# Two gathers without loops, expert weights on SyncE's queue, and an ELU whose minus one travels with beta

## The chip, the cores and the metric

The kernel runs on one core of one Trainium2 chip. The metric is the device time of one execution in microseconds (us); the kernel before took 5639.15 us, the median of three executions (5635.93 to 5641.06).

## The reference

A graph of 6250 nodes with 256 features and 206250 weighted edges goes through four steps, each added to `x`:

```python
x = x + segment_sum(edge_weight * (layernorm(x) @ W.T)[dst], src)         # L0 gnn
x = x + moe0(layernorm(x))      # 6 experts, 2 of them per node, three layers, softmax router
x = x + elu(attention_mean)     # L1 gnn: two heads, e = exp(-leaky(score)), sum(e*h[dst])/sum(e)
y = layernorm(x) + moe1(layernorm(x))   # 16 experts, 2 per node, two layers
x = x + (y - mean(y)) / sqrt(var(y) + eps) * gamma + beta
```

`elu(m)` is `m` above zero and `exp(m) - 1` below, which is `max(m, 0) + min(exp(m), 1) - 1`. What follows it, `layernorm(x)`, takes each row's mean away, so a constant added to a row of `x` does not reach it.

## The kernel before, in words

`X` is the node table in SBUF, 49 tiles of 128 rows (and one for padding). The program is a chain of stages with a barrier after each; every engine has its own instruction stream, and semaphores order them.

- `sort_and_project` (0 to 982 us) sorts the edges by destination tile into columns of 128 edges.
- `gather_sum0` (982 to 2476 us) adds the edges of L0. It works in `ROUNDS` = 26 rounds of 16 positions of 4 columns. In 11 of the positions (far) GpSimd (POOL) asks for each column's 128 source rows with an indirect DMA (L1040), 44 in a round; in the other 5 (near) TensorE (PE) finds them in an SBUF table (L1175). PE then sums each column by a matmul with a spot matrix (L1195), and VectorE (DVE) builds the spots (L1049) and adds the sums into the tile that a number in SBUF names (L1067). Eight slots hold rows, so POOL is ahead of PE by eight positions at most.
- `route`, `experts`, `combine` for the first mixture of experts (2476 to 3160 us). `route` normalizes 7 tiles at a time (a lot), computes the logits, picks two experts and has POOL send each row to its expert's region (L1422). At its start ScalarE (ACT) asks for the experts' weights `m["W"]` (L1578), 4.7 MB in three DMAs here.
- `gather_heads` (3160 to 4775 us): 52 rounds of 4 groups of 8 columns. POOL gathers (L2370, 22 in a round), ACT scales each row by its attention weight (L2547), PE sums (L2621), DVE adds to `acc` (L2467). PE and DVE read tile numbers into registers at each group (L952, `TENSOR_LOAD`).
- `finish_heads` (4775 to 4827 us): 7 lots. ACT divides five tiles of a lot (L2727) and DVE two (L2699), ACT takes `Exp` (L2733) and `Relu` (L2737), DVE makes `min(e, 1) + relu` (L2710) and adds it and -1 to `X` (L2714), which SyncE (SP) loads back from DRAM lot by lot (L2686).
- `route` of the second mixture (4827 to 5005 us). Its weights are 16.8 MB in two DMAs of ACT. SP here also writes each normalized tile to DRAM (L1386); a buffer of 14 tiles means that the norm of lot i waits until the rows of lot i-2 have been stored and sent.
- `experts` (5005 to 5505 us): 38 iterations of three blocks. PE does the products; POOL sends each finished block back (L1799) in a loop of its own.
- `combine` (5505 to 5640 us): tile by tile DVE adds the two experts' rows (L2089, L2097), takes the moments (L2103, L2108), centers (L2126), scales (L2134) and adds beta (`shift`, L2140); then SP stores the tile.

Both gathers give each engine a `body(i, first, last)` and run it through `rounds_of`, which writes out round 0 and the last round and puts the rounds between them in a hardware loop:

```python
    body(0, True, False)
    with engine.Fori(1, rounds - 1) as i:
        body(i, False, False)
    body(rounds - 1, False, True)
```

In the loop `i` is a register, so semaphore counts and column numbers are computed by register instructions; in the rounds written out they are constants.

Of the kernel before, what the change touches and what calls it, by code (L numbers as in the profile page):

```python
# [30 lines left out]
P = 128  # L31
# [910 lines left out]
def rounds_of(engine, body, rounds=ROUNDS):  # L942

    body(0, True, False)
    with engine.Fori(1, rounds - 1) as i:
        body(i, False, False)
    body(rounds - 1, False, True)
# [292 lines left out]
LOT = 7  # L1240
# [38 lines left out]
def route(nc, sem, bank, c, a, dram, layer, m):  # L1279
# [8 lines left out]
    with ExitStack() as ctx, stage(nc, sem) as (sem, pool_sem):  # L1288
# [81 lines left out]
        with nc.Block() as block:  # L1370

            @block.sync
            def _(sp):
# [5 lines left out]
                else:  # L1379
                    sp.dma_start(w2[:, :, :], a[m["router_w2"]].rearrange("(k p) e -> p k e", p=P)).then_inc(w_in, 16)  # L1380
                sp.dma_start(b2[:, :], a[m["router_b2"]].rearrange("(o e) -> o e", o=1).to_broadcast([P, E])
                             ).then_inc(w_in, 16)
                if L == 1:
# [319 lines left out]
def experts(nc, sem, bank, c, a, dram, layer, m):  # L1703
# [6 lines left out]
    with ExitStack() as ctx, stage(nc, sem) as (sem, pool_sem):  # L1710
# [15 lines left out]
        b_in = sem(f"e{L}_b_in")  # L1726
        b_turned = sem(f"e{L}_b_turned")
# [21 lines left out]
        with nc.Block() as block:  # L1749

            @block.sync
            def _(sp):
                for n in range(NL - 1):
                    sp.dma_start(brow[n][:, :], a[m["b"][n]].rearrange("e (k p) -> (e k) p", p=P)).then_inc(b_in, 16)
                def load(at, s):
                    sp.dma_start(xb[:, s, :], dram["sent"][L][bass.ds(at, P), :]).then_inc(xb_in[s], 16)
# [36 lines left out]
            def _(pool):  # L1793
                with pool.Fori(0, ITER) as i:
                    for s in range(BR):
# [5 lines left out]
                            y[:, s, :], None).then_inc(y_out[s], 16)  # L1801
                for s in range(BR):
# [110 lines left out]
def combine(nc, sem, bank, c, a, dram, layer, m, out=None):  # L1913
# [7 lines left out]
    with ExitStack() as ctx, stage(nc, sem) as (sem, pool_sem):  # L1921
# [19 lines left out]
        if final:  # L1941
# [3 lines left out]
            beta = sb("beta", [P, D], F32)  # L1945
# [3 lines left out]
            tile_done = sem(f"c{L}_tile_done")  # L1949
# [32 lines left out]
        NW = 2 if final else 5  # L1982
# [13 lines left out]
        with nc.Block() as block:  # L1996

            @block.sync
            def _(sp):
# [7 lines left out]
                if final:  # L2007
                    for t, name in ((gamma, "L1_ffn_gamma"), (beta, "L1_ffn_beta")):
# [8 lines left out]
                    def store(i, s):  # L2017
                        sp.wait_ge(tile_done, i * LOT + (s + 1))
# [29 lines left out]
            def _(dve):  # L2048
# [99 lines left out]
                if final:  # L2148
                    ends = [(shift, 9), (scale, 8), (invert, 7), (center, 7)]
# [507 lines left out]
def finish_heads(nc, sem, c, dram, acc):  # L2657

    with ExitStack() as ctx, stage(nc, sem) as (sem, pool_sem):
# [10 lines left out]
        relu_ready = sem("f_relu_ready")  # L2670
# [10 lines left out]
        with nc.Block() as block:  # L2681
# [8 lines left out]
            def _(dve):  # L2690
# [12 lines left out]
                for i in range(NLOT):  # L2703
# [8 lines left out]
                    dve.wait_ge(x_in[i], 16)  # L2712
# [115 lines left out]
```

## Time and profile before

| what | value |
|---|---|
| median of 3 executions | 5639.15 us (5635.93 to 5641.06) |
| profiled execution, its time / its span | 5642.2 us / 5640.5 us |
| PE, PE weight load busy | 72%, 56% |
| DVE, ACT, POOL busy | 72%, 48%, 53% |
| gather_sum0 | 982 to 2476 us |
| gather_heads, finish_heads | 3160 to 4775, 4775 to 4827 us |
| route, experts, combine of the second mixture | 4827 to 5005, to 5505, to 5640 us |

The shares are averages over stages with different limits, so each stage is read by itself: a window of the trace gives each engine's busy time in it, the view of waits says what ended an engine's idle time, and the timeline gives single instructions. "issue" is time in which an engine waited for nothing that the profile shows: its own sequencer was at work or had no instructions. Rows that end in q (DVEq, PEldq) are instructions of the sequencer itself.

### The profile page before, as it was taken

What the parts mean: (1) busy time and instruction counts of PE and PEld (TensorE: products, weight loads), DVE (VectorE), ACT (ScalarE), POOL (GpSimd) and SP (SyncE); (2) the same over time, 40 slices, a digit from 0 to 9 for tenths busy, and PEclk for the clock granted to TensorE, in tenths of its full rate; (3) what the DMA queues carried; (4) which work ended last, traced back from release to release, by engine and by line L of the source; (5) the groups of instructions that cost most, each with busy time, mean ns of one, the idle gap of its engine ahead of it and who ended that gap; (6) DMA issues with size and microseconds to landing.
All of it is one profiled execution on the core that took longest, in us unless ns stands there. A gap on an engine that the chain in (4) does not pass through costs nothing. (4 is left out here: it accounts for less than half of the span.)

```text
span 5640.5 us, 119536 instructions
## 1 busy us (share of the span) xinstructions
PE 4070.0 (72%) x18787; PEld 3165.8 (56%) x18788; DVE 4077.9 (72%) x11105; ACT 2733.4 (48%) x7959; POOL 2996.3 (53%) x2875
## 2 busy tenths in 40 slices
PE   0244210999999898975996688888888887359990
PEld 0233210766666666764885566667666665346660
DVE  7999996777777777774446788888888887533338
ACT  6655432333333333332443477777777777313331
POOL 2433433777777777755221477777777775342220
PEclk9755555999999999986998899999999999569995
DMA  4000001433333333333445544444444444533336
GB/s 106 4 17 20 6 0 34 118 115 115 113 113 112 110 112 111 111 106 102 115 116 148 154 123 125 124 123 123 122 124 123 124 124 126 204 114 92 93 92 187
DMA packets 439794, 592.34 MB, mean 105 GB/s; under 512 B 139044, under 2 KB 347864, under 8 KB 439224
## 3 DMA queue, kind: packets, MB, share of 16 engines
q0 software_dynamic: 130320, 358.58, 21.3%
q1 hardware_dynamic: 292280, 210.22, 15.1%
q10 hardware_dynamic: 16976, 21.50, 1.1%
q14 instruction: 186, 1.52, 0.1%
q8 instruction: 32, 0.52, 0.0%
HBM read 495.46 MB, written 97.45 MB: 105 GB/s over the span
## 5 line engine op out<-in xcount | busy, mean ns | idle before, releaser
L2370 POOL DMA_INDIRECT X<-table,g_place x1144 | 1132.1, 990 | 468.1 <-issue 321.8
L1040 POOL DMA_INDIRECT b_rows<-table,b_place x1144 | 1105.1, 966 | 408.1 <-issue 333.6
L2621 PE MATMUL ps<-X 128*128 128x258 f32 x3328 | 890.4, 396 | 200.7 <-ACT X L2547 116.8
L2547 ACT ACTIVATE X<-X,g_e 128x129 f32<-128x129 f32 x3328 | 1025.2, 391 | 0.1
L1195 PE MATMUL ps<-b_rows,b_spot 128*128 128x256 f32 x3328 | 896.5, 394 | 101.2 <-DVE X L1067 91.0
L1067 DVE TENSOR_TENSOR X<-X,ps 128x256 f32 x1664 | 699.6, 420 | 264.2 <-PE ps L1195 110.6
L2621 PEld LDWEIGHTS ps<-X 128*128 128x128 f32 x3328 | 593.3, 192 | 375.9 <-issue 282.0
L2467 DVE TENSOR_TENSOR acc<-acc,ps 128x258 f32 x1664 | 699.8, 421 | 117.4 <-PE ps L2621 54.0
L1195 PEld LDWEIGHTS ps<-b_rows,b_spot 128*128 128x128 f32 x3328 | 609.9, 193 | 302.3 <-issue 229.2
L1889 PE MATMUL ps<-m_W,e_hT 128*128 x2616 | 766.1, 423 | 7.2 <-DVE e_z L1828 6.2
L1132 ACT ACTIVATE b_rows<-ps,first_w 128x256 f32<-128x256 f32 x520 | 245.7, 473 | 938.2 <-PE ps L1175 934.7
L1175 PE MATMUL ps<-first_T,b_hot 128*128 x2288 | 610.1, 394 | 52.6 <-DVE b_hot L1057 29.9
L560 POOL TENSOR_TENSOR mark<-keys 128x832 f32<-128x832 f32 (+2 forms) x130 | 340.4, 2619 | 572.8 <-DVE keys L642 572.8
L2436 DVE TENSOR_SCALAR X<-iota,edge_src 128x128 f32<-128x128 f32 x1664 | 479.0, 289 | 133.8 <-PE ps L2621 131.6
L1799 POOL DMA_INDIRECT dram_back<-e_y,e_slot x218 | 211.0, 968 | 672.2 <-DVE e_slot L1820 357.6
L1175 PEld LDWEIGHTS ps<-first_T,b_hot 128*128 128x128 f32 x2288 | 430.7, 195 | 168.0 <-issue 103.0
L1889 PEld LDWEIGHTS ps<-m_W,e_hT 128*128 128x128 f32 x2616 | 455.9, 191 | 119.1 <-issue 80.5
L1049 DVE TENSOR_SCALAR b_spot<-iota,edge_src,first_w 128x128 f32<-128x128 f32 x1144 | 423.6, 370 | 122.0 <-issue 72.7
L2577 PE MATMUL ps<-T,g_hot 128*128 x1664 | 454.0, 397 | 11.1 <-DVE g_hot L2409 10.4
L1828 DVE COPY e_z<-ps 128x256 f32<-128x256 f32 (+1 forms) x322 | 167.1, 519 | 362.8 <-PE ps L1889 362.8
L1855 ACT ACTIVATE e_hT<-ps,e_B 128x128 f32<-128x128 f32 x872 | 259.9, 366 | 281.8 <-PE ps L1877 281.8
L2577 PEld LDWEIGHTS ps<-T,g_hot 128*128 128x128 f32 x1664 | 320.2, 197 | 74.8 <-issue 20.1
(311 smaller groups left out, 5534.4 us busy)
## 6 DMA issues: line engine op xcount, KB each, us to landing
e_xb<-dram_sent SPq DMA_DIRECT2D x218, 129.0 KB
c_yr<-dram_back SPq DMA_DIRECT2D x98, 256.0 KB, 3.1
b_rows<-table,b_place POOLq DMA_INDIRECT x1144
X<-table,g_place POOLq DMA_INDIRECT x1144
b_near_rows<-near_rows SPq DMA_DIRECT2D x130, 128.0 KB
m_W<-in_L_ffn_w_dram ACTq DMA_DIRECT2D x2, 8192.0 KB
e_last_b<-in_L_ffn_b_dram SPq DMA_DIRECT2D x114, 128.0 KB, 4.6
e_last_b<-in_L_ffn_expert_b_dram SPq DMA_DIRECT2D x104, 128.0 KB, 4.1
```

The source lines that it names most:

```text
L1040: nc.gpsimd.indirect_dma_start(rows[:, n % SLOTS, k, :], None, dram["table0"][:, :], bass.IndirectOffsetOnAxis(place[:, j, k:k + 1], 0)).t ...
L1049: nc.vector.tensor_scalar(spot[:, FARS[j] % SLOTS, k, :], iota[:, :], c["src"][:, bass.ds(g, 1)], c["w"][:, bass.ds(g, 1)], ALU.is_equal, ...
L1067: nc.vector.tensor_tensor(at, at, sum_ps[k], ALU.add).then_inc(added, 1)
L1175: last = nc.tensor.matmul(found_ps[k], hot[:, d % HOTS, t, k, :], T0[:, bass.ds(tiles[d][k] + t, 1), :].rearrange("p a d -> p (a d)"), sta ...
L1195: nc.tensor.matmul(sum_ps[k], spot[:, n % SLOTS, k, :], rows[:, n % SLOTS, k, :], start=True, stop=True).then_inc(summed, 1)
L1889: last = nc.tensor.matmul(psZ[s][:, 0:widths[n + 1]], hT[:, s, k, :], W[n][:, bass.ds(expert, 1), k, :].rearrange("p a f -> p (a f)"), sta ...
L2370: nc.gpsimd.indirect_dma_start(rows[:, q, k, :], None, dram["table1"][:, :], bass.IndirectOffsetOnAxis(place[:, q, k:k + 1], 0)).then_inc( ...
L2436: nc.vector.tensor_scalar(spot[:, q, k, :], iota[:, :], c["src"][:, bass.ds(column(i, q, k), 1)], None, ALU.is_equal).then_inc(spot_ready, 1)
L2467: nc.vector.tensor_tensor(at, at, bank[k % MAINS][:, 0:2 * HW], ALU.add).then_inc(added, 1)
L2547: made = nc.scalar.activation(rows[:, q, k, h * HW:(h + 1) * HW], rows[:, q, k, h * HW:(h + 1) * HW], ACT.Copy, scale=e_[:, q, k, h:h + 1])
L2577: last = nc.tensor.matmul(found_bank[k], hot[:, q // 2, t, q % 2 * PAIR + k, :], T1[:, bass.ds(tile + t, 1), 0:ROW1].rearrange("p a d -> p ...
L2621: nc.tensor.matmul(bank[k % MAINS][:, 0:2 * HW], spot[:, q, k, :], rows[:, q, k, 0:2 * HW], start=True, stop=True).then_inc(summed, 1)
```

## The change

Four edits. `rounds_of` writes out every round, in both gathers and on all five engines. The experts' weights are asked for by SP, behind the router's small weights and ahead of the stores of the normalized tiles. In `finish_heads` DVE adds `max(mean, 0)` to `X` as soon as the mean is there and `min(exp, 1)` after it, ACT's `Relu` is gone, and so is the -1. The -1 is joined to beta in one row (`shift_row` = beta - 1), which POOL adds to `X`, two tiles at a time, in 25 of the 38 iterations of its loop in the second `experts`; `combine` no longer has `shift`, and SP stores a tile after `scale`.

```diff
 def rounds_of(engine, body, rounds=ROUNDS):
-    body(0, True, False)
-    with engine.Fori(1, rounds - 1) as i:
-        body(i, False, False)
-    body(rounds - 1, False, True)
+    for i in range(rounds):
+        body(i, i == 0, i == rounds - 1)
...
+                for n, W in enumerate(m["W"]):
+                    sp.dma_start(W[:, :, :, :], a[m["w"][n]].rearrange("e (k p) f -> p e k f", p=P)).then_inc(W_in, 16)
                 if L == 1:
                     for t in range(NT):
                         sp.wait_ge(xn_ready, t + 1)
...
             def _(act):
-                for n, W in enumerate(m["W"]):
-                    act.dma_start(W[:, :, :, :], a[m["w"][n]].rearrange("e (k p) f -> p e k f", p=P)).then_inc(W_in, 16)
...
+                shifts = (NT + 1) // 2 if L == 1 else 0
+                if L == 1:
+                    pool.wait_ge(beta_in, 16)
+                    nc.gpsimd.tensor_scalar(shift_row[:, :], shift_row[:, :], -1.0, None, ALU.add).then_inc(lowered, 1)
+                    pool.wait_ge(lowered, 1)
+                    with pool.Fori(0, shifts) as i:
+                        send(i)
+                        both = c["X"][:, bass.ds(i * 2, 2), :]
+                        nc.gpsimd.tensor_tensor(both, both, spread(shift_row[:, :], 2), ALU.add)
+                with pool.Fori(shifts, ITER) as i:
+                    send(i)
...
-                        sp.wait_ge(tile_done, i * LOT + (s + 1))
+                        sp.wait_ge(scaled, i * LOT + (s + 1))
...
-                def shift(i, s):
-                    dve.wait_ge(scaled, i * LOT + (s + 1))
-                    dve.sem_inc(turn, 1)
-                    nc.vector.tensor_tensor(whole(i, s), whole(i, s), beta[:, :], ALU.add).then_inc(tile_done, 1)
...
-                    ends = [(shift, 9), (scale, 8), (invert, 7), (center, 7)]
+                    ends = [(scale, 8), (invert, 7), (center, 7)]
...
-                    dve.wait_ge(relu_ready, i + 1)
-                    nc.vector.scalar_tensor_tensor(r, e, 1.0, r, ALU.min, ALU.add).then_inc(grown, 1)
+                    dve.wait_ge(x_in[i], 16)
+                    dve.wait_ge(mean_ready, i + 1)
+                    dve.wait_ge(dve_means, (i + 1) * DVE_TILES)
+                    nc.vector.scalar_tensor_tensor(xs, r, 0.0, xs, ALU.max, ALU.add).then_inc(grown, 1)
+                    dve.wait_ge(exp_ready, i + 1)
                     dve.wait_ge(grown, i + 1)
-                    nc.vector.scalar_tensor_tensor(xs, r, -1.0, xs, ALU.add, ALU.add).then_inc(added, 1)
+                    nc.vector.scalar_tensor_tensor(xs, e, 1.0, xs, ALU.min, ALU.add).then_inc(added, 1)
...
-                    nc.scalar.activation(flat(mean[:, s, :, :, :]), flat(mean[:, s, :, :, :]),
-                                         ACT.Relu).then_inc(relu_ready, 1)
```

The order of PE's instructions at the top of the loop of `gather_heads`, before (`edge_near` holds the near tiles' numbers, `g_parts` the scores, `T` the table; ISA and REGISTER_ALU rows are register arithmetic):

```order
L2608 MATMUL ps<-g_parts,g_turned_spot 128x6
L945 UNCONDITIONAL_BRANCH
L945 ISA
L952 TENSOR_LOAD edge_near
L952 ISA
L952 TENSOR_LOAD edge_near
L2615 ISA
L2619 REGISTER_ALU
L2621 MATMUL ps<-X 128x258
L2615 REGISTER_ALU
L2619 REGISTER_ALU
L2621 MATMUL ps<-X 128x258
```

At the same place of a round after the change (its lines are nine further down):

```order
L2617 MATMUL ps<-g_parts,g_turned_spot 128x6
L950 TENSOR_LOAD edge_near x2
L2630 MATMUL ps<-X 128x258 x2
L2586 ISA
L2586 MATMUL ps<-T,g_hot 128x260
```

The branch and the register instructions between the loads and ahead of the first two sums are gone; both loads stay. On SP at the start of the second `route`, before:

```order
L1380 DMA r_w<-in_L_ffn_gate_w_dram 128x2x16
L1381 DMA r_b<-in_L_ffn_gate_b_dram 128x16
L1386 DMA dram_xn<-r_xr 128x256 x49
```

and after:

```order
L1378 DMA r_w<-in_L_ffn_gate_w_dram 128x2x16
L1379 DMA r_b<-in_L_ffn_gate_b_dram 128x16
L1382 DMA m_W<-in_L_ffn_w_dram 128x32x512
L1382 DMA m_W<-in_L_ffn_w_dram 128x64x256
L1386 DMA dram_xn<-r_xr 128x256 x49
```

The two weight DMAs now stand in SP's stream between the router's weights and the 49 stores.

## Rows read from the trace of the kernel before

**Rows 1.** Windows: length, busy us of PE, PEld, DVE, ACT, POOL, clock, DMA share, GB/s.

```profile
982.00:2476.00 1494.00, 1357.26 (x5616) 1040.62 (x5616) 1106.15 (x3091) 522.14 (x1448) 1105.11 (x1144) 0.97 0.39 113
...
3160.00:4775.00 1615.00, 1396.43 (x7277) 1106.75 (x7275) 1359.46 (x4673) 1213.19 (x4053) 1127.08 (x1140) 0.97 0.46 121
```

**Rows 2.** Windows, gather_sum0: the last but one round of the loop, then its last.

```profile
2316.81:2375.13 58.32, 52.41 (x217) 40.05 (x217) 42.59 (x121) 20.11 (x56) 42.21 (x44) 0.97 0.39 111
2375.13:2427.94 52.81, 50.48 (x217) 39.10 (x217) 41.50 (x118) 20.05 (x56) 39.50 (x42) 1.00 0.38 107
```

**Rows 3.** Timelines of DVE, then PE, where a round of gather_sum0 starts: start, us.

```profile
1155.12 0.42 DVE L1067 TENSOR_TENSOR X<-X,ps 128x256 f32 x1 [4.00 <-issue]
...
1155.68 2.02 PE L1195 MATMUL ps<-b_rows,b_spot 128*128 128x256 f32 x4 [3.13 <-DVE X L1067]
```

**Rows 4.** POOL's gathers in gather_sum0: count, min/median/max ns, starts; then its timeline.

```profile
L1040 POOL DMA_INDIRECT b_rows<-table,b_place x1144: 947/953/1272, 982.1 to 2466.0; - x191
...
1035.80 0.95 POOL L1040 DMA_INDIRECT b_rows<-table,b_place  x1 [0.30 <-issue]
```

**Rows 5.** Windows, gather_heads: round 0 (written out), round 14 of the loop.

```profile
3184.78:3213.95 29.17, 26.52 (x142) 22.43 (x140) 25.32 (x88) 26.24 (x90) 18.66 (x19) 0.97 0.37 95
3614.23:3644.58 30.35, 26.32 (x140) 20.70 (x141) 25.89 (x90) 23.25 (x79) 22.46 (x23) 1.00 0.48 128
```

**Rows 6.** Timelines of PE, then DVE, where round 14 starts.

```profile
3614.23 1.12 PE L2621 MATMUL ps<-X 128*128 128x258 f32 x4 [1.78 <-ACT X L2547]
...
3615.38 0.29 DVE L2436 TENSOR_SCALAR X<-iota,edge_src 128x128 f32<-128x128 f32 x1 [1.50 <-PE ps L2621]
```

**Rows 7.** Sequencer instructions of L945 and L952, the same place, then of L945 at 1150 us.

```profile
L945 PEldq COMPARE_BRANCH  x1: 215/215/215, 3612.3 to 3612.3; - x1
...
L952 PEldq TENSOR_LOAD <-edge_near x2: 304/427/550, 3612.7 to 3613.4; - x2
...
L945 DVEq COMPARE_BRANCH  x1: 62/62/62, 1150.8 to 1150.8; - x1
L945 DVEq FUSED_REGOPS  x1: 104/104/104, 1154.1 to 1154.1; - x1
```

**Rows 8.** Lines in 4775 to 4827 us, finish_heads: count, busy us, mean ns, idle before.

```profile
L2727 ACT ACTIVATE f_mean<-acc,f_inv 128x128 f32<-128x128 f32 x70 | 21.1, 386 | 6.3 <-DVE f_inv L2691 6.3
L2710 DVE SCALAR_TENSOR_TENSOR f_mean<-f_grown_exp,f_mean 128x1792 f32<-128x1792 f32 x7 | 14.2, 2025 | 14.9 <-ACT f_mean L2737 14.9
L2733 ACT ACTIVATE f_grown_exp<-f_mean 128x1792 f32<-128x1792 f32 x7 | 11.9, 1697 | 0.2
```

**Rows 9.** ACT's weight DMAs (min/median/max ns), and what DVE and PE waited for.

```profile
L1578 ACTq DMA_DIRECT2D m_W<-in_L_ffn_w_dram x2: 469/8088/15707, 4827.2 to 4827.7; - x2
...
DVE r_rstd L1451 <- ACT r_dev L1583: 14.7, 1, 14.7
...
PE ps L1640 <- DMA r_b<-in_L_ffn_router_b_dram: 11.1, 1, 11.1
```

**Rows 10.** Windows, second route: DMA share and GB/s while the weights arrive.

```profile
4865.00:4885.00 20.00, 9.64 (x46) 9.37 (x46) 12.12 (x45) 2.99 (x8) 13.67 (x14) 0.50 1.03 359
```

**Rows 11.** POOL's timeline in experts; POOL's adds while sorting (page).

```profile
5212.50 0.97 POOL L1799 DMA_INDIRECT dram_back<-e_y,e_slot  x1 [0.98 <-DVE e_y L1825]
5221.18 0.97 POOL L1799 DMA_INDIRECT dram_back<-e_y,e_slot  x1 [7.71 <-DVE e_slot L1820]
...
L560 POOL TENSOR_TENSOR mark<-keys 128x832 f32<-128x832 f32 (+2 forms) x130 | 340.4, 2619 | 572.8 <-DVE keys L642 572.8
```

**Rows 12.** DVE's timeline in combine; what it waited for in all 49 tiles (lines).

```profile
5561.35 0.43 DVE L2140 TENSOR_TENSOR X<-X,c_beta 128x256 f32 x1
5561.68 0.49 DVE L2134 SCALAR_TENSOR_TENSOR X<-c_w,c_rstd,X 128x256 f32 x1
...
5563.72 0.43 DVE L2140 TENSOR_TENSOR X<-X,c_beta 128x256 f32 x1
...
L2140 DVE TENSOR_TENSOR X<-X,c_beta 128x256 f32 (+1 forms) x49 | 20.8, 425 | 0.1
```

More of the change, by code:

```diff
@@ L1726, in experts @@
         b_in = sem(f"e{L}_b_in")
+        if L == 1:
+            shift_row = sb("shift_row", [P, D], F32)
+        beta_in = sem(f"e{L}_beta_in")
+        lowered = sem(f"e{L}_lowered")
         b_turned = sem(f"e{L}_b_turned")
@@ L1754, in _ @@
                     sp.dma_start(brow[n][:, :], a[m["b"][n]].rearrange("e (k p) -> (e k) p", p=P)).then_inc(b_in, 16)
+                if L == 1:
+                    sp.dma_start(shift_row[:, :], a["L1_ffn_beta"].rearrange("(o d) -> o d", o=1).to_broadcast([P, D])
+                                 ).then_inc(beta_in, 16)
                 def load(at, s):
@@ L1793, in _, with send @@
             def _(pool):
-                with pool.Fori(0, ITER) as i:
+                def send(i):
                     for s in range(BR):
@@ L1801, in _ @@
                             y[:, s, :], None).then_inc(y_out[s], 16)
+                shifts = (NT + 1) // 2 if L == 1 else 0
+                if L == 1:
+                    pool.wait_ge(beta_in, 16)
[7 more added lines that the diff above has]
+                    send(i)
                 for s in range(BR):
@@ L1944, in combine @@
             gamma = sb("gamma", [P, D], F32)
-            beta = sb("beta", [P, D], F32)
             xn_in = [sem(f"c{L}_xn_in{s}") for s in range(LOT)]
@@ L1948, in combine @@
             scaled = sem(f"c{L}_scaled")
-            tile_done = sem(f"c{L}_tile_done")
             stored = sem(f"c{L}_stored")
@@ L1981, in combine @@
             psX = bank[7]
-        NW = 2 if final else 5
+        NW = 1 if final else 5
         def whole(i, s):
@@ L2007, in _ @@
                 if final:
-                    for t, name in ((gamma, "L1_ffn_gamma"), (beta, "L1_ffn_beta")):
+                    for t, name in ((gamma, "L1_ffn_gamma"),):
                         sp.dma_start(t[:, :], a[name].rearrange("(o d) -> o d", o=1).to_broadcast([P, D])
@@ L2669, in finish_heads @@
         exp_ready = sem("f_exp_ready")
-        relu_ready = sem("f_relu_ready")
+        turn = sem("f_turn")
         grown = sem("f_grown")
@@ L2707, in _ @@
                     e, r = flat(grown_exp[:, s, :, :, :]), flat(mean[:, s, :, :, :])
-                    dve.wait_ge(relu_ready, i + 1)
-                    nc.vector.scalar_tensor_tensor(r, e, 1.0, r, ALU.min, ALU.add).then_inc(grown, 1)
+                    xs = X[:, i * LOT:(i + 1) * LOT, :].rearrange("p t d -> p (t d)")
+                    dve.wait_ge(x_in[i], 16)
+                    dve.wait_ge(mean_ready, i + 1)
+                    dve.wait_ge(dve_means, (i + 1) * DVE_TILES)
+                    dve.sem_inc(turn, 1)
+                    nc.vector.scalar_tensor_tensor(xs, r, 0.0, xs, ALU.max, ALU.add).then_inc(grown, 1)
+                    dve.wait_ge(exp_ready, i + 1)
                     dve.wait_ge(grown, i + 1)
-                    dve.wait_ge(x_in[i], 16)
-                    xs = X[:, i * LOT:(i + 1) * LOT, :].rearrange("p t d -> p (t d)")
-                    nc.vector.scalar_tensor_tensor(xs, r, -1.0, xs, ALU.add, ALU.add).then_inc(added, 1)
+                    dve.sem_inc(turn, 1)
+                    nc.vector.scalar_tensor_tensor(xs, e, 1.0, xs, ALU.min, ALU.add).then_inc(added, 1)
             @block.scalar
@@ L2734, in _ @@
                                          ACT.Exp).then_inc(exp_ready, 1)
-                    act.wait_ge(exp_ready, i + 1)
-                    nc.scalar.activation(flat(mean[:, s, :, :, :]), flat(mean[:, s, :, :, :]),
-                                         ACT.Relu).then_inc(relu_ready, 1)
 def build(nc, a, out):
```

## The prediction

> **What bounds the kernel now.** I read the windows by stage first, then the timelines and waits where a stage's rhythm breaks. The two gathers take 1494 and 1615 us of 5640 [rows 1], 55% of the span, so each has to be known by what paces it. In gather_sum0 PE is busy for 1357 of 1494 us and POOL for 1105, which looks like PE. But POOL's busy time leaves out 0.30 us ahead of each of its 1144 gathers, which stands there as "issue", no wait [rows 4]: POOL needs 1105.1 + 1144 x 0.30 = 1448 us for this stage whatever the others do. A round of the loop takes 58.3 us [rows 2], POOL's 44 gathers take 1448 / 26 = 55.7. So PE paces the stage and POOL is 2.6 us a round behind it as a limit. In gather_heads a round takes 30.35 us with PE busy 26.3, DVE 25.9, ACT 23.3 and POOL 22.5 [rows 5]; no engine is full, and what fills the rest are stalls at the groups' starts. finish_heads is paced by ACT, the second route by a chain across DVE, PE and ACT, the second experts by PE, and combine by DVE, which idles 0.1 us before its 49 shifts [rows 12].
>
> **The loop's jump in gather_sum0.** At a round's start DVE waits 4.00 us for nothing the profile shows, and PE 3.13 us for DVE's add [rows 3]. The sequencer rows say where: the branch at 1150.8, the next register instruction at 1154.1 [rows 7], 3.3 us in which DVE had no instructions. The 24 rounds of the loop pay it 24 times. The last round of the loop is followed by no jump: 52.81 us instead of 58.32, with the same 217 matmuls [rows 2]. Written out, PE needs 52.8 a round and POOL 55.7, so POOL becomes the bound. POOL now runs from 982.1 to 2467.0, 1484.9 us [rows 4]; it will need 1448 to 1453 (its gathers took 55.9 in rounds in which it did not wait). That is 34 us, and PE, which ends 9 us behind POOL's last gather now because it is late, should end some 5 behind: **38 us** in all, bounds 28 and 46.
>
> **The same in gather_heads.** Here the jump costs DVE nothing like that; PE's branch takes 0.215 us, and register instructions stand around the two loads of tile numbers, of 0.55 and 0.30 [rows 7]. PE idles 1.78 us there and DVE 1.50 [rows 6]. That PE's wait is put down to ACT is a wrong name: PE's sequencer was at its loads until 3614. The loads stay, the branch and arithmetic go. The nearest row for a round without them is round 0, written out already: 29.17 us against 30.35, with the clock even lower (0.97 against 1.00) [rows 5]. 50 looped rounds x 1.18 = 59 us; **60 us** with the short spells of half clock that follow the 1.78 us stall in some rounds. Bounds: 15 (only the branch, since DVE may be the next limit) and 75.
>
> **Weights asked for by SP.** ACT's second DMA takes 15.7 us to issue, ACT's first square root stands behind it, and DVE waits 14.7 us for that root [rows 9]. On SP it is issued beside DVE's statistics, so the first norm comes 14.7 earlier. But the stores of the normalized tiles now stand behind 16.8 MB. At 359 GB/s, with the DMA engines full [rows 10], 16.8 MB need 47 us from 4828, and POOL's sends share that rate, so about 4880, and a lot's 0.9 MB of stores end at about 4883. The norm of lot 2 must wait for the stores of lot 0; it ran at 4885.4 and would be ready at 4871. It will run at about 4883, and every later lot follows it: **2.5 us** are left of 14.7. This takes it that one issuer's transfers are served in order. The bounds are 14.7 (they are not) and -5 (the stores come later still). In the first route there are no such stores; ACT's root comes 4 earlier and the router's small weights, for which PE waited 11.1 us [rows 9], no longer share the engines with 4.7 MB: between 0 and 11, **7 us**, since the norm, not they, is then last.
>
> The Trainium skill, DMA: Bandwidth & Descriptors, in its section Queues, rings and completion order, says that SP and ACT each own one ring on the same 16 engines and that descriptors are consumed in ring order. By that rule the move costs the order of the stores, and the term is 2.5; without it it would be 14.7. No row here shows the two kinds on one queue.
>
> **ELU.** ACT makes a lot in 21.1/7 + 11.9/7 + 11.9/7 = 6.4 us, and DVE waits for it [rows 8]. Without Relu ACT needs 4.7; DVE needs (14.2 + 14.2 + 5.2)/7 = 4.8 and some gaps, 4.95, and becomes the bound. 7 x (6.4 - 4.95) = 10, and DVE starts at the first mean instead of after Exp and Relu, less a wait for the first lot of `X` from DRAM: **12 us**, bounds 8 and 14.
>
> **Beta.** Shift goes: 49 x 0.33 (5561.35 to 5561.68) of a tile's 2.37 us [rows 12], **16 us**. Its cover is none, DVE is the bound. The loads then have to bring a tile in 2.04 us; bounds 10 and 18. POOL's adds go where POOL idles 7.7 us after the third send of an iteration [rows 11]. 512 elements by the adds of 832 in 2.62 us are 1.6 us; in PE-bound iterations that is nothing, below it nothing either since nothing is removed. The upper end is 25 x 2.62 = 65, if each add held DVE's copies back for its whole length and PE behind them; I take 0, the idle time being the nearest row.
>
> The Trainium skill, SBUF — State Buffer, in its section SBUF: two separate sides, says that GpSimd and VectorE exclude each other for a whole instruction, VectorE only in a two-port mode or with two SBUF inputs. VectorE's long instructions here read PSUM, so the rule adds nothing, unless the copy counts: then up to 0.8 of each add, 20 us in all.
>
> **Sum.** 38 + 60 + 2.5 + 7 + 12 + 16 = 135.5, from the profiled execution's 5642.2: 5506.7; the median is 3 us under that execution, so **5503 us**.
>
> **Rivals.** (a) gather_heads gives little. With PE's gap shorter, DVE's adds, its own load of 16 numbers and POOL's gathers may be late next; DVE's 25.9 busy of 30.35 speak for it, round 0 against. At 0.4 a round it is 20 instead of 60: 5543. (b) POOL's pace is no floor in gather_sum0, its 0.30 us being register work that constants remove. Against it: the gap is 0.30 in round 0 too, where all is constant already [rows 4]. The stage would then run at 52.8: 24 x 5.5 = 132 instead of 38, 5409. (c) Slower: instructions that run in a line must be brought in all the time. In the loop of gather_heads they were there; now every round is new text. If each round meets one stall like DVE's 3.3 us at the jump [rows 7], gather_heads loses 50 x 3.3 = 165 against the forecast: 5668, slower by 29. It decides from 135.5/50 = 2.7 us a round. For it: 3.3 us is what missing text costs. Against: the rounds that are written out show no such stall, the body in gather_sum0 has it at the jump alone. (d) The router's order is worse than reckoned, or POOL's adds do hold DVE: 5 to 65 more, within the range or just above.
>
> **How the numbers follow.** A measurement of this kernel tells 0.2%, 11 us, from no change. Chances: forecast 0.62, its own range 5480 to 5528; (a) 0.24; (b) 0.04; (c) 0.06; (d) 0.04. The range takes the forecast with its bounds, (a) and most of (d): 5458 to 5562. Faster 0.92, same 0.02 (a mild (c)), slower 0.06.
>
> **What would show it.** gather_sum0 at about 1456 us with POOL never idle beyond 0.30 and no 4 us issue wait on DVE; if PE still waits 3 us once a round for DVE, the jump was not it. gather_heads at about 1555 with rounds of 29.2; at 30 it is (a), at 32 and more with issue waits on DVE or PE it is (c). DVE's wait for the root gone and a wait for stores or sends before the norm of lot 2 at about 4883 less what came before; no such wait, and transfers of one issuer are not in order. Lots of 4.95 us in finish_heads, 2.04 us a tile in combine, and iterations of the second experts as long as before. A total above 5562 or under 5458 would make it wrong.

## The result and the profile after

The changed kernel takes **5472.65 us** (median of 4 executions, 5469.04 to 5476.51) against 5638.88 for the kernel before (4 executions): a ratio of 0.9706, 95% interval 0.9689 to 0.9722, so 166 us or 2.9% faster. The forecast of 5503 was 30 us above it. The profiled execution took 5469.04 with a span of 5467.1; it is compared with the 5642.2 of before.

The windows by stage of the changed kernel, with the columns of [rows 1]: gather_sum0, first route, gather_heads, finish_heads, second route, second experts, combine.

```profile
982.00:2442.00 1460.00, 1303.43 (x5616) 1036.20 (x5616) 1092.44 (x3093) 528.28 (x1445) 1105.63 (x1144) 0.99 0.40 116
2442.00:2629.00 187.00, 96.12 (x495) 89.91 (x494) 88.86 (x392) 59.49 (x146) 95.92 (x104) 0.60 0.33 109
3115.00:4629.00 1514.00, 1354.51 (x7280) 1144.52 (x7280) 1352.81 (x4690) 1190.65 (x4053) 1146.52 (x1144) 0.99 0.51 132
4629.00:4670.00 41.00, 0.00 (x0) 0.00 (x0) 34.24 (x30) 32.91 (x77) 0.00 (x0) 0.54 0.50 157
4670.00:4872.00 202.00, 82.20 (x370) 74.27 (x371) 93.00 (x345) 28.02 (x74) 97.26 (x106) 0.52 0.58 195
4872.00:5352.00 480.00, 473.85 (x2010) 319.39 (x2009) 156.08 (x448) 169.54 (x557) 141.66 (x139) 1.00 0.38 92
5352.00:5467.00 115.00, 0.00 (x0) 0.00 (x0) 100.56 (x344) 15.70 (x50) 0.31 (x1) 0.50 0.75 226
```

Each stage is taken from its first typical instruction to its last (first gather of POOL to last matmul or last add, last add to first send, and so on), in the same way in every kernel of this document:

| stage | before | after | change | forecast |
|---|---|---|---|---|
| gather_sum0 | 1493.8 | 1460.6 | -33.2 | -38 |
| first route | 192.1 | 186.6 | -5.5 | -7 |
| gather_heads | 1621.5 | 1514.4 | **-107.1** | -60 |
| finish_heads | 50.9 | 40.1 | -10.8 | -12 |
| second route | 203.8 | 202.5 | -1.3 | -2.5 |
| second experts | 478.8 | 480.3 | +1.5 | 0 |
| combine | 131.8 | 114.8 | -17.0 | -16 |

Six of the seven terms are right to 5 us. gather_heads gave 107 us where 60 had been forecast, 47 us more, and more than its upper bound of 75.

How far such a stage time can be trusted is seen over the fourteen kernels of this document: the second experts took 478.8 to 480.6 us in all of them. The first route took 185.8 to 188.5 us in the six whose experts' weights SP asks for and 189.4 to 192.8 in the eight where ACT does. So the change is worth 3.7 us there by the means of the two groups; 5.5 is what the one pair shows.

The lines of POOL's gathers, gather_sum0 first (count, min/median/max ns, first and last start), and POOL's timeline there, against [rows 4]:

```profile
L1038 POOL DMA_INDIRECT b_rows<-table,b_place x1144: 949/953/1282, 981.8 to 2435.0; - x191
...
L2379 POOL DMA_INDIRECT X<-table,g_place x1144: 947/953/1681, 3115.1 to 4615.8; - x191
...
1089.11 0.95 POOL L1038 DMA_INDIRECT b_rows<-table,b_place  x1 [0.30 <-PE ps L1193]
1090.36 0.95 POOL L1038 DMA_INDIRECT b_rows<-table,b_place  x1 [0.30 <-issue]
```

POOL now gathers without a pause, but for 7 us at the very start of gather_heads. (2435.0 - 981.8) / 1143 is 1.271 us a gather in gather_sum0, and (4615.8 - 3115.1) / 1143 is 1.313 in gather_heads; the gap is 0.30 whether the row puts it down to issue or to PE, so that name says nothing. In gather_heads before, 1144 gathers took 1599.8 us or 1.398 each, so POOL was waiting there.

47 rounds of gather_heads, from PE's first sum of round 3 to that of round 50, of the kernel before:

```profile
3275.81:4718.76 1442.95, 1257.19 (x6580) 996.60 (x6581) 1221.20 (x4230) 1096.23 (x3667) 1021.69 (x1034) 0.98 0.46 123
```

and of the changed one:

```profile
3231.05:4574.50 1343.45, 1218.03 (x6580) 1031.19 (x6581) 1208.88 (x4231) 1075.13 (x3668) 1030.16 (x1029) 1.00 0.52 133
```

A round takes 1442.95 / 47 = 30.70 before and 1343.45 / 47 = 28.58 after: 2.1 us, not 1.18. The second figure is 22 gathers of 1.30.

A smaller part of the 2.1 us is TensorE's clock. Most rounds of the kernel before took 30.4 us, but ten took 31.2 to 32.5. Two neighbours, rounds 5 and 6 (the clock is the third number from the end):

```profile
3336.62:3369.11 32.49, 29.11 (x141) 23.93 (x141) 26.19 (x90) 23.49 (x80) 22.73 (x24) 0.89 0.45 121
3369.11:3399.46 30.35, 26.31 (x141) 20.70 (x141) 26.10 (x90) 23.16 (x79) 21.50 (x22) 1.00 0.47 123
```

In the slow one the granted clock is at its lower level (1.2 GHz for 2.4, 0.50 in the trace) for some 3 us behind PE's idle stretch of 1.79 us at the round's start, and again behind one of 1.49 us in its middle. The ten rounds cost 16 us together. In the changed kernel PE is never idle for over 1.4 us once the stage runs, and every round after the first has a clock of 0.99 or more, so these 16 us are part of the 107.

### The profile page after: what moved, and what is told of

The parts are those of the page before. It is cut to its first block and busy times, and to the rows that moved or that the text cites. A ratio compares the mean times of both kernels' runs of the same rounds, so it can differ in the third digit from the quotient of the medians.

```text
span 5467.1 us, 98492 instructions
## 1 busy us (share of the span) xinstructions
PE 3973.5 (73%) x18787; PEld 3197.4 (58%) x18788; DVE 4035.2 (74%) x11055; ACT 2705.4 (49%) x7952; POOL 3043.9 (56%) x2901
## 5 line engine op out<-in xcount | busy, mean ns | idle before, releaser
L2379 POOL DMA_INDIRECT X<-table,g_place x1144 | 1146.5, 1002 | 355.5 <-issue 284.2
L1193 PE MATMUL ps<-b_rows,b_spot 128*128 128x256 f32 x3328 | 867.6, 390 | 152.6 <-DMA b_rows<-table,b_place 135.0
L2630 PE MATMUL ps<-X 128*128 128x258 f32 x3328 | 864.3, 387 | 137.1 <-ACT X L2556 115.9
L2630 PEld LDWEIGHTS ps<-X 128*128 128x128 f32 x3328 | 612.2, 190 | 239.2 <-issue 154.0
L1173 PE MATMUL ps<-first_T,b_hot 128*128 x2288 | 592.4, 386 | 21.4 <-DVE b_hot L1055 20.6
L2445 DVE TENSOR_SCALAR X<-iota,edge_src 128x128 f32<-128x128 f32 x1664 | 509.8, 307 | 90.0 <-PE ps L2630 88.9
L1047 DVE TENSOR_SCALAR b_spot<-iota,edge_src,first_w 128x128 f32<-128x128 f32 x1144 | 420.9, 368 | 33.2 <-PE ps L1193 2.3
L2586 PE MATMUL ps<-T,g_hot 128*128 x1664 | 436.2, 385 | 11.3 <-DVE g_hot L2418 10.6
```

The source lines that it names most:

```text
L1047: nc.vector.tensor_scalar(spot[:, FARS[j] % SLOTS, k, :], iota[:, :], c["src"][:, bass.ds(g, 1)], c["w"][:, bass.ds(g, 1)], ALU.is_equal, ...
L1173: last = nc.tensor.matmul(found_ps[k], hot[:, d % HOTS, t, k, :], T0[:, bass.ds(tiles[d][k] + t, 1), :].rearrange("p a d -> p (a d)"), sta ...
L1193: nc.tensor.matmul(sum_ps[k], spot[:, n % SLOTS, k, :], rows[:, n % SLOTS, k, :], start=True, stop=True).then_inc(summed, 1)
L2379: nc.gpsimd.indirect_dma_start(rows[:, q, k, :], None, dram["table1"][:, :], bass.IndirectOffsetOnAxis(place[:, q, k:k + 1], 0)).then_inc( ...
L2445: nc.vector.tensor_scalar(spot[:, q, k, :], iota[:, :], c["src"][:, bass.ds(column(i, q, k), 1)], None, ALU.is_equal).then_inc(spot_ready, 1)
L2586: last = nc.tensor.matmul(found_bank[k], hot[:, q // 2, t, q % 2 * PAIR + k, :], T1[:, bass.ds(tile + t, 1), 0:ROW1].rearrange("p a d -> p ...
```

## The experiments

Three questions were open: what holds gather_sum0 and gather_heads back in the loops, what bounds them now, and whether the small terms came from the edits they were put down to.

### Whose loop costs what

Four kernels, each the kernel before with only some engines' rounds written out, and one execution of each.

```diff
 def rounds_of(engine, body, rounds=ROUNDS):
+    if engine.engine == mybir.EngineType.PE:
+        for i in range(rounds):
+            body(i, i == 0, i == rounds - 1)
+        return
     body(0, True, False)
     with engine.Fori(1, rounds - 1) as i:
```

The others have `DVE`, then both, then all but these two in the condition.

> The kernel before with only PE's two gather loops written out. gather_sum0 took 1493.8 us before (first gather to last matmul) and 1460.6 after; theory A, that DVE's 3.3 us at its jump is what held that stage, expects 1492 to 1495 here, its rival, that PE's own register work did, 1461. gather_heads took 1621.5 us before (first gather to last add) and 1514.4 after, 107 us less where 60 were forecast. Theory H1, PE's register work ahead of each group of eight sums makes the groups of 7.7 us that become 7.05, expects 1515 to 1530 here; H2, DVE's does, expects 1615 to 1622; H3, each engine's alone holds the others, expects 1600 to 1622 for every single one.

> The kernel before with only DVE's two gather loops written out. Theory A expects gather_sum0 at 1460 to 1463 us with POOL at 55.9 us a round; its rival 1485 or more. gather_heads: H1 expects 1610 to 1622, H2 1515 to 1530, H3 1600 to 1622.

> Both PE's and DVE's loops written out, those of ACT, POOL and SP left. gather_sum0: theory A 1460 to 1463. gather_heads: H1, H2 and H3 (if PE and DVE are the pair) all expect 1514 to 1530; above 1560 the register work of ACT or POOL is part of it.

> The loops of ACT, POOL and SP written out, those of PE and DVE left. gather_sum0: theory A 1492 to 1495 (DVE still jumps). gather_heads: H1, H2, H3 1610 to 1622; 1580 or less means that ACT's or POOL's register work took part.

| written out | time | gather_sum0 | gather_heads | its round |
|---|---|---|---|---|
| none (before) | 5638.15 | 1493.8 | 1621.5 | 30.70 |
| PE | 5593.08 | 1483.2 | 1583.2 | 29.96 |
| DVE | 5588.18 | 1464.0 | 1593.8 | 30.17 |
| PE and DVE | 5500.41 | 1461.2 | 1515.9 | 28.67 |
| ACT, POOL, SP | 5639.40 | 1491.7 | 1623.0 | 30.69 |
| all (after) | 5472.65 | 1460.6 | 1514.4 | 28.58 |

In gather_sum0 DVE alone gives 30 of 33 us. PE alone gives 10.6, where theory A expected nothing; perhaps PE with fewer register instructions makes up some of its wait for DVE, but no run shows that by itself. In **gather_heads** none of the three theories is right: PE alone brings 38, DVE alone 28, and both together 106, 40 more than the sum. Each engine shortens its own start of a group and then waits for the other: in 3300 to 4600 us PE waits 56.7 us for DVE's spots when PE alone is written out, for 2.0 before, and DVE's adds wait 68.7 us for PE's sums when DVE alone is, for 40.5. The loops of ACT, POOL and SP cost nothing. The timeline of DVE at the start of round 14, before, was in [rows 6]; here is the same instruction after:

```profile
3541.00 0.49 DVE L2445 TENSOR_SCALAR X<-iota,edge_src 128x128 f32<-128x128 f32 x1 [0.87 <-PE ps L2630]
```

DVE waits 0.87 us for 1.50, and the median time from the start of DVE's last add of one group to the start of its first add of the next fell from 2.52 to 1.61 us at the round's start and from 2.12 to 1.61 in its middle, where DVE loads its 16 tile numbers the second time.

### The jump, and what a jump costs

Two ways to touch the jump and leave the register arithmetic. The first puts a hint at the loop's top that names DVE's jump ahead of time; the second makes a pass of the loop two rounds long on all engines.

```diff
-    with engine.Fori(1, rounds - 1) as i:
+    with engine.bass.Fori(1, rounds - 1, 1, engines=[engine.engine],
+                          hint_back_edge=engine.engine == mybir.EngineType.DVE) as i:
         body(i, False, False)
```

```diff
-    with engine.Fori(1, rounds - 1) as i:
-        body(i, False, False)
+    with engine.Fori(0, (rounds - 2) // 2) as h:
+        body(h * 2 + 1, False, False)
+        body(h * 2 + 2, False, False)
```

> The kernel before with two rounds in each pass of the loop on all engines: half the jumps, all the register arithmetic. gather_sum0, theory A: half the stalls, 1474 to 1480 us. gather_heads: theory R, that the register arithmetic at the groups' starts costs the 107 us, expects 1610 to 1622 (and more, should a body of two rounds no longer fit the buffer and DVE stall 3 us a pass); theory J, that the jump costs it, expects 1560 to 1575.

With the hint gather_sum0 took **1461.5 us**, the whole gain of writing it out, and gather_heads 1624.3, nothing; the total was 5610.72. DVE's lines in 1000 to 2400 us, before:

```profile
L1067 DVE TENSOR_TENSOR X<-X,ps 128x256 f32 x1554 | 653.3, 420 | 246.2 <-PE ps L1195 96.7 <-issue 91.0 <-DVE X L1067 53.1
```

and with the hint:

```profile
L1068 DVE TENSOR_TENSOR X<-X,ps 128x256 f32 x1604 | 674.4, 420 | 210.1 <-PE ps L1196 128.7 <-DVE X L1068 73.4 <-issue 1.4
```

The issue wait goes from 91.0 to 1.4 us. In the same 1400 us the queue q14, which brings instructions, moves 120 packets before and 9 with the hint (156 with two rounds a pass). So the wait was for instructions of the loop's body, and with the hint they are hardly brought in again.

DVE's stall also costs clock. PE is idle for 3.13 us behind it [rows 3], and this is what PE was granted next, in the kernel before:

```profile
1155.60:1157.70 2.10, 2.02 (x5) 1.64 (x6) 1.26 (x3) 0.00 (x0) 1.49 (x3) 0.53 0.34 109
1157.70:1160.00 2.30, 2.30 (x9) 1.72 (x7) 1.99 (x6) 0.46 (x1) 1.97 (x2) 0.69 0.39 114
```

The clock is at the lower level for some 3 us, and PE's first four operations take 2.02 us where four take 1.03 at the full clock. With the hint the mean clock of 1000 to 2400 us is 1.00, for 0.97.

With two rounds a pass gather_sum0 took 1461.6, not the 1474 to 1480 expected: half the stalls are hidden entirely behind POOL. gather_heads became slower, 1674.4 us for 1621.5. The sequencer rows of DVE's jump in gather_heads, of the kernel before:

```profile
L945 DVEq COMPARE_BRANCH  x1: 56/56/56, 3613.6 to 3613.6; - x1
L945 DVEq FUSED_REGOPS  x1: 74/74/74, 3613.8 to 3613.8; - x1
```

and of the kernel with two rounds a pass:

```profile
L945 DVEq COMPARE_BRANCH  x1: 63/63/63, 3622.6 to 3622.6; - x1
L945 DVEq FUSED_REGOPS  x1: 104/104/104, 3626.3 to 3626.3; - x1
```

A jump costs DVE 0.2 us with the body of one round of gather_heads and 3.7 with the body of two; 25 passes make 24 such jumps, and 53 us are 2.2 for each. In 3200 to 4600 us q14 moves 133 packets here and 3 in the kernel before. So the body of one round stays where DVE finds it, and that of two does not.

The rounds of this run alternate. One in which DVE stalls takes 33.1 us (median), and the next, at whose start DVE does not jump at all, takes 30.5, no less than the 30.4 of the kernel before, where it jumps every time. So DVE's jump is not what costs in gather_heads, and the hint, which changed nothing there, says the same. That leaves the register arithmetic of PE's and DVE's groups and PE's own branch, which still stands in the rounds of 30.5. What is shown is that PE's and DVE's loops are the cost together; how it divides between PE's branch and the arithmetic is open.

### What bounds the gathers now

This kernel leaves out some of the gathers, so it does not compute the reference; it only shows what follows POOL's pace.

```diff
                         for k in range(QUAD):
+                            if k == 3 and not first and j % 2 == 1:
+                                continue
                             nc.gpsimd.indirect_dma_start(
...
+                            if k == OCT - 1 and not first:
+                                continue
                             nc.gpsimd.indirect_dma_start(
```

> The changed kernel with fewer gathers from the second round on: in gather_sum0 the last column of 5 of the 11 far positions is not fetched (39 gathers a round for 44), in gather_heads the last column of each group (18 for 22); the old rows are summed again, all other work is the same. Theory P, that POOL's 1.27 and 1.30 us a gather bound both stages now, expects gather_sum0 to fall from 1460.6 us to about 1380 (PE's 52.8 a round) and gather_heads from 1514.4 to about 1468 (the 27.8 of the rounds in which POOL was still ahead). Its rival, that the chain of PE, DVE and ACT is the bound of gather_heads and POOL only follows, expects 1505 to 1515 there.

The whole took 5268.88 us, once. gather_heads took 1468.1 us with a round of 27.69, and POOL now pauses 279 times: POOL was the bound at 28.6, and the chain of PE, DVE and ACT comes 0.9 us a round behind it. gather_sum0 took **1303.1**, far under the 1380 expected from PE's supposed 52.8. Its window:

```profile
982.00:2285.00 1303.00, 1273.18 (x5616) 1026.94 (x5616) 1085.91 (x3092) 520.78 (x1449) 988.25 (x1019) 1.00 0.40 117
```

PE does the same 5616 operations, now busy for 98% of the stage, and a round takes 49.7 us; the 52.81 of the loop's last round [rows 2] was no floor of PE's. But 49.7 is not PE's floor either: POOL still never pauses, and its 39 gathers of 1.274 come to 49.7 by themselves. PE needs 49.7 us or less. All the 157 us came from POOL's count: 5 gathers of 1.271 a round are 6.4 us, times 25 is 159. It also explains the run with two rounds a pass. A looped round took 57.9 us in the mean, 8.2 over 49.7; if that is paid once a pass, two rounds need 2 x 49.7 + 8.2 = 108 or less, and POOL needs 111.8. This is worked out, not measured by itself.

That asks for a kernel with fewer gathers that does all its work. Six near positions of 16 for five, so that PE finds four more columns of a round in the table:

```diff
-NEARS, FARS = (0, 3, 6, 9, 12), (1, 2, 4, 5, 7, 8, 10, 11, 13, 14, 15)
+NEARS, FARS = (0, 2, 5, 7, 10, 13), (1, 3, 4, 6, 8, 9, 11, 12, 14, 15)
...
-        FIND_AFTER = {(3, 1): 0, (3, 3): 1, (2, 1): 2, (1, 1): 3}
-        COPY_AFTER = {3: (0, 1), 2: (2,), 1: (3,)}
+        FIND_AFTER = {(2, 0): 0, (2, 2): 1, (1, 0): 2, (1, 2): 3}
+        COPY_AFTER = {3: (), 2: (0, 1), 1: (2, 3)}
```

> The kernel of the run with the weights split, with six near positions of 16 in gather_sum0 for five: POOL gathers 40 columns a round for 44, PE finds four more in three tiles each (12 matmuls a round more) and ACT copies them; gather_heads does the same work as before. Theory P (POOL's 1.27 us a gather is all that bounds gather_sum0) expects a round of 50.9 us and the stage at 1330 us for 1461, total near 5328. Its rival, that PE is close behind, reckons 12 times 0.39 to 0.46 us on top of at most 49.5 and expects a round of 52 to 55 and the stage at 1360 to 1435. gather_heads stays at 1514 to 1517 by both.

It does all the work of the reference and is slower than the kernel it started from (the one with the weights split, below): 5490.09 us, ratio to before 0.9734 (0.9718 to 0.9751), gather_sum0 at 1489.7 and a round of 57.0. Both theories' times were too low. The rows of PE's finds (the matmuls that pick near rows out of the table), in the changed kernel, and four of them in its timeline:

```profile
L1173 PE MATMUL ps<-first_T,b_hot x2288: 378/379/787, 985.0 to 2425.1; 128*128 x191
...
1201.26 1.03 PE L1173 MATMUL ps<-first_T,b_hot 128*128 x4
```

and with six near positions, with a window of 1000 us of it:

```profile
L1173 PE MATMUL ps<-first_T,b_hot x2912: 379/379/787, 985.5 to 2463.7; 128*128 x195
...
1200.00:2200.00 1000.00, 964.01 (x4212) 779.22 (x4211) 744.62 (x2071) 408.00 (x1125) 681.32 (x701) 1.00 0.39 107
```

624 more, 24 a round and not 12: one matmul of the program stands in the trace as two. But each row's 0.379 us overlaps the next: four take 1.03 us, so they start 0.216 apart, and 24 more cost 5.2 us, not the 9.1 that their lengths add up to. The reckoned 12 x 0.39 to 0.46 = 4.7 to 5.5 was right by two errors that cancel. PE's busy time agrees: 982.47 us of 1000 in the kernel with fewer gathers is 48.9 a round, 964.01 of 1000 here is 54.9, 6.0 more. POOL is no bound here: it pauses 102 times for 174 us in all, where it never paused with five. PE is, at 96% busy, with 2.1 us a round in which it is idle, for 0.9. The order of the finds and the buffer of their rows changed too, and which of these makes PE wait is open. With five near positions POOL needs 55.9 and PE 49.7 or less; with six POOL needs 50.9 and PE's round is 57, so the larger of the two grows.

### The weights' place on SP's queue

One kernel asks for the second mixture's weights between the stores, one has ACT ask again.

```diff
                     for t in range(NT):
                         sp.wait_ge(xn_ready, t + 1)
                         sp.dma_start(tile_rows(dram["xn"], t), xr[:, t % RING, 0:D]).then_inc(xn_out[t % RING], 16)
+                        if t in (LOT - 1, 2 * LOT - 1):
+                            ask(t // LOT)
```

> The changed kernel with SP asking for the second mixture's weights in two steps among the stores: the first DMA behind the stores of lot 0, the second behind those of lot 1. Theory Q, that one issuer's transfers are served in order and the normalized lot 2 waited 11.0 us for the stores of lot 0 behind 16.8 MB, expects the second route at 190 to 192 us for 202.5 and a total 10 to 12 us under the changed kernel's. Its rival, that the full DMA engines delay the stores whatever their place, expects 200 to 205.

> The changed kernel with ACT asking for the experts' weights again. If the move to SP gave 5.5 us in the first route (192.1 to 186.6) and 1.3 in the second (203.8 to 202.5), those two come back: 192 and 204. If the first 5.5 came from elsewhere (the stage before it ends otherwise now), the first route stays at 187.

In the changed kernel DVE's first write of lot 2 waits (timeline of DVE, second route):

```profile
4726.53 0.41 DVE L1461 TENSOR_SCALAR r_xr<-X,r_moments,r_rstd 128x256 f32<-128x256 f32 x1 [10.96 <-DMA dram_xn<-r_xr]
```

With the weights split:

```profile
4717.70 2.03 DVE L1467 TENSOR_SCALAR r_xr<-X,r_moments,r_rstd 128x256 f32<-128x256 f32 x6
...
4721.01 0.41 DVE L1467 TENSOR_SCALAR r_xr<-X,r_moments,r_rstd 128x256 f32<-128x256 f32 x1 [1.28 <-DMA dram_sent<-r_xr,r_places]
```

The wait is gone, the second route takes **191.0 us** for 202.5, and the kernel 5457.99 us (5455.81 to 5459.44), ratio to before 0.9682 (0.9666 to 0.9698): theory Q, and the fastest version here that does all the work. Its median is 14.7 us under the changed kernel's where 10 to 12 were expected, but the kernel before was 3.6 us faster too when it was measured beside this one; 11.5 us of it stand in the second route. With ACT asking again the whole takes 5476.53 us and the routes 191.0 and 204.7: 4.4 and 2.2 us come back, so the first route's gain does belong to this edit. In the second, 202.5 to 204.7 with ACT over eight kernels against 200.8 to 203.4 with SP asking at once over four, 1 or 2 us is all that can be said. PE's wait for the router's bias shows it, after:

```profile
PE ps L1637 <- DMA r_b<-in_L_ffn_router_b_dram: 6.3, 1, 6.3
```

and with ACT asking:

```profile
PE ps L1638 <- DMA r_b<-in_L_ffn_router_b_dram: 10.4, 1, 10.4
```

### Beta and ELU

```diff
-                        both = c["X"][:, bass.ds(i * 2, 2), :]
-                        nc.gpsimd.tensor_tensor(both, both, spread(shift_row[:, :], 2), ALU.add)
...
+                    nc.vector.scalar_tensor_tensor(whole(i, s), whole(i, s), -1.0, beta[:, :], ALU.add,
+                                                   ALU.add).then_inc(tile_done, 1)
```

> The changed kernel without POOL's adds; combine adds beta and the minus one at each tile's end in one DVE operation. combine is expected back at 131 to 132 us from 114.8 (49 times 0.33), and the second experts at 479 for 480.3 if POOL's adds cost 1 to 2 us there, at 480.3 if they cost nothing; if they cost what their length is worth to DVE, 475 or less.

combine took 132.5 us and the second experts 480.4, total 5488.94: the shift costs 17.7 us in combine, and POOL's adds cost nothing that can be told from the spread of a microsecond (480.3 with them). POOL's timeline after shows where one goes, and that it takes 1.28 us, not the 1.6 of the estimate:

```profile
5029.88 0.96 POOL L1803 DMA_INDIRECT dram_back<-e_y,e_slot  x1 [0.98 <-DVE e_y L1841]
5030.86 1.28 POOL L1815 TENSOR_TENSOR X<-X,e_shift_row 128x512 f32 x1
5038.53 0.98 POOL L1803 DMA_INDIRECT dram_back<-e_y,e_slot  x1 [6.39 <-DVE e_slot L1836]
```

It fills a part of the 7.7 us in which POOL idled [rows 11]. An add of a later iteration, the copy of DVE that starts 0.04 us into it, and the next copy, beside which POOL is idle:

```profile
5069.06 1.27 POOL L1815 TENSOR_TENSOR X<-X,e_shift_row 128x512 f32 x1
...
5069.10 0.69 DVE L1844 COPY e_z<-ps 128x512 f32<-128x512 f32 x1 [1.83 <-PE ps L1905]
5071.16 0.69 DVE L1844 COPY e_z<-ps 128x512 f32<-128x512 f32 x1 [1.37 <-PE ps L1905]
```

The first copy starts and ends within the add and takes the same 0.69 us.

```diff
+                    act.wait_ge(exp_ready, i + 1)
+                    nc.scalar.activation(flat(mean[:, s, :, :, :]), flat(mean[:, s, :, :, :]),
+                                         ACT.Relu).then_inc(relu_ready, 1)
...
-                    dve.wait_ge(mean_ready, i + 1)
-                    dve.wait_ge(dve_means, (i + 1) * DVE_TILES)
+                    dve.wait_ge(relu_ready, i + 1)
```

> The changed kernel with ACT's Relu back behind Exp, DVE's early addition waiting for it; DVE's two operations stay as they are after the change. If ACT's pace (6.4 us a lot with Relu, 4.7 without) was what held finish_heads, the stage is back at 49 to 51 us (last add of gather_heads to last add of the stage) from 40.1; if the early addition by itself brought the gain, it stays at 42 or less. Nothing else changes, total 5479 to 5484.

finish_heads is back at 51.2 us, the total 5484.29: DVE's new pair of operations gives nothing as long as Relu stands before it. In this run the early addition has to wait for Relu, so it does not by itself tell ACT's shorter pace from DVE's earlier start. The lots do: they follow each other at 6.38 us before and in this run, at 4.90 after the change, and 7 x 1.48 = 10.4 of the 10.8 us. DVE's first addition in finish_heads with Relu kept:

```profile
L2723 DVE SCALAR_TENSOR_TENSOR X<-f_mean,X 128x1792 f32<-128x1792 f32 x7 | 14.2, 2025 | 14.4 <-ACT f_mean L2749 7.4 <-issue 7.0
```

and in the changed kernel:

```profile
L2723 DVE SCALAR_TENSOR_TENSOR X<-f_mean,X 128x1792 f32<-128x1792 f32 x7 | 14.1, 2018 | 3.7 <-DMA X<-dram_home 3.7
```

The idle time before it is 14.4 us and 3.7; the 3.7 are the first lot of `X` from DRAM, the discount in the forecast.

## Why the prediction was right, and where it was not

- **gather_sum0**, 38 forecast, 33.2 measured. The mechanism held at every step: the stall at DVE's jump (the hint alone gives 32.3), and POOL as the bound after it. The stage ended 5 us later than reckoned because POOL's rounds were 55.9, the upper end of what was reckoned, and PE ended 6.5 us behind the last gather. "Written out, PE needs 52.8 a round" was wrong, it is 49.7 or less, and harmless only because POOL was slower than both. The working also took the 5.5 us between a looped round and the last for the stall; 3.3 us are, and the half clock behind it is a part of the rest. And 24 looped rounds jump back 23 times, not 24, which matters to rival (b) alone. Rival (b), that POOL's 0.30 us goes away with constants, is refuted: it is 0.30 in every row.
- **gather_heads**, 60 forecast with bounds 15 and 75, 107.1 measured. The failed step is "the nearest row for a round without them is round 0, written out already: 29.17 us against 30.35". Both numbers were poor. The 30.35 was a common round; the mean over 47 was 30.70, since ten took 31.2 to 32.5 at a granted clock of 0.95 to 0.89. For these 1 us in all was added (the 60 for 59), and they were worth 16. Round 0 is the start of the stage and even written out as before it took 28.5 in the new trace; its second and third groups took 7.11 and 6.88 us in the trace of before, and four groups at that pace are 28. The bound to use was the one used for gather_sum0 in the same text: POOL's busy time plus 0.30 us a gather. From [rows 1] that is 1127.08 / 1140 + 0.30 = 1.29 us, times 22 is 28.4 a round, so up to 2.3 us a round or 120 in all were there, and no more; 107 came. It was applied to one gather and not to the other. The measured gather, 1.30, is within 1% of it.
- **Rival (a)**, that gather_heads gives 20, is refuted as a whole, but half of its reasoning holds: PE alone written out gives 38 of 107, because DVE is the next limit. DVE was no limit in the changed kernel only because DVE is written out too.
- **Rival (c)**, that instructions written in a line must be brought in and stall, did not occur: once gather_heads runs PE is idle for at most 1.4 us at a time, and PE's gaps of up to 3.2 us in gather_sum0 end with the rows of a gather. DVE does idle for up to 2.2 us before the addition that needs gathered rows (L2461), 31 times and 23.9 us in all, and the profile calls it "issue". It is the wait for POOL: with fewer gathers and the rounds written out all the same, it is 0.4 us. The transfers themselves are there. The queues that bring instructions (packets, MB, share), in 3200 to 4600 us of the kernel before

```profile
q8 instruction: 3, 0.05, 0.0%
q14 instruction: 3, 0.02, 0.0%
```

  and of the changed one:

```profile
q8 instruction: 81, 1.33, 0.4%
q14 instruction: 122, 1.00, 0.2%
```

  Written in a line they come ahead of the need. What stalls is a jump back whose body has to be brought in again, as the run with two rounds a pass shows a second time.
- **Weights on SP**: 2.5 and 7 forecast, 1.3 and 5.5 measured in the one pair, 1.6 and 3.7 by the means of all kernels. In the first route that is half of the forecast: PE's wait for the router's bias did not go, it shrank from 11.1 us to 6.3, so this wait and not the norm is still last. The second route went as worked out: DVE's write of lot 2 was let go at 4726.5, 57 us after the stage's start, where 4883 - 4826 = 57 had been forecast, so nearly all of the 14.7 us was given back, and the split order brings 11.5 of it home. The Trainium skill, DMA: Bandwidth & Descriptors, in its section Queues, rings and completion order, has descriptors of one ring consumed in ring order; the 10.96 us wait, and its going when the weights stand behind the stores, agree.
- **ELU**: 12 and 10.8; the lots follow each other at 4.90 us, forecast 4.95.
- **Beta**: 16 and 17.0, with nothing in the second experts. The Trainium skill, SBUF — State Buffer, in its section SBUF: two separate sides, would have let each of POOL's adds block DVE only if DVE's copies from PSUM counted as one of its cases; by the prediction's estimate up to 20 us hung on that. The stage took 480.3 us with the adds and 480.4 without, and a copy starts 0.04 us into an add and takes its usual 0.69 us: they do not count. So neither half of rival (d) came.

Against the profiled executions the sum was short by 38 us, 173.2 for 135.5: 47 in gather_heads, less 9 net in the other six terms. The median of the changed kernel lies 3.6 us over its profiled execution where 3 under had been reckoned, which leaves 30, and the range held the time. That was in part luck: what it allowed for gather_heads ended at 75, and room meant for other terms took up the rest.

## What to carry to other kernels

An engine that issues gathers has a floor of its busy time plus its fixed gap per gather; work it out for every stage it feeds, not only for the one where it looks tight, and let that floor be the upper bound of any gain there. When the loops of two engines that wait for each other both cost something, undoing one shows a third of the gain: price them together. Gaps of 1.5 to 3 us in front of PE were followed by half the clock here, once a round or more rarely, so read the granted clock of the slow rounds beside that of the common one. Before a long body is written out, look at the branch in the sequencer rows: if what costs is missing instructions behind the jump (3.3 us here, against 0.2 where the body fits), a hint gives the same for no added code. Before two transfers share a queue, ask who waits for the later one, and put the large one behind what is needed first.

## What the runs showed of the hardware that had not been expected

- A prefetch hint at the loop's top took DVE's stall at the jump from 3.3 us to 0.3 (branch, hint and first register instruction at 1147.35, 1147.60 and 1147.67), and the packets of q14 in 1000 to 2400 us from 120 to 9.
- A DVE body that jumps in 0.2 us as one round of gather_heads jumps in 3.7 as two.
- Behind an idle stretch of 3.13 us PE was granted half the clock for some 3 us. Behind stretches of 1.8 us the same happened in some rounds and not in others.
- A matmul of the program in 32-bit floats is two operations of 0.379 us in PE's rows, but they start 0.216 us apart: an added one costs 0.43 us, not 0.76.
- POOL's gap of 0.30 us ahead of a gather is the same with register and with constant operands, and the same whether the row calls it issue or a wait for PE.
